# Contraction matmuls placed between the groups of triple products, GpSimd left with gathers only, the last chunk's rows transposed one unit ahead

### Which function is being tuned?

```python
def _cin_layer(X, prev_x, W, b):
    x_i = jnp.einsum('bmd,bhd->bmhd', X, prev_x).reshape(bsz, m * h, d)
    return jnp.einsum('oc,bcd->bod', W, x_i) + b[None, :, None]

prev_x = e
for W, b in ((W0, b0), (W1, b1)):
    x_i = _cin_layer(e, prev_x, W, b)
    cin_outs.append(x_i.sum(axis=2))
    prev_x = x_i
z = jnp.concatenate(cin_outs, axis=1)
h = jnp.concatenate([z, dense_ctx], axis=1)
h = jnp.maximum(h @ W_top1 + b_top1, 0.0)
h = jnp.maximum(h @ W_top2 + b_top2, 0.0)
y = h @ W_top3
```

### What was edited?

Four things are rearranged, and nothing is computed otherwise.

1. TensorE in chunks 1 to 3: the contraction of chunk q - 1 is cut into 15 parts instead of 4, and one part follows each group of triple products (none behind the first group of a chunk). The row transposes of the unit two ahead move from before the quarter of the contraction to the end of the step.
2. The same in chunk 0 with the weight matmuls: one or two rows x follow each group.
3. GpSimd's products and its part of the fold go to VectorE. The fold raises its counter after each pair of shifts, so that the first coefficient transposes can start before it is done.
4. The four units of the last chunk are transposed one unit ahead instead of two: behind group 3 of the unit before, ahead of that group's part of the contraction. ScalarE and VectorE make their `xx` and gram copies and their products behind both of their copies of groups in that step.

```diff
-        W_PARTS = [(16, 17, 19, 21), (21, 22, 24, 26), (26, 28, 30, 32)]
+        W_PARTS = [(16, 17, 18, 19, 21), (21, 22, 23, 24, 26), (26, 27, 29, 30, 32)]
...
         def transpose_coef(pe, n):
-            if n == 0:
-                pe.wait_ge(fold_step, 2)
-            if n == HALF // 4:
-                pe.wait_ge(fold_step, 3)
-                pe.wait_ge(pool_step, 2)
+            if n < HALF and n % 4 == 0:
+                pe.wait_ge(fold_step, 2 + n // 4)
...
         def copy_coef(eng, copy, n):
             if n == COPIER.index(COPIER[n]):
-                eng.wait_ge(fold_step, 3)
-                eng.wait_ge(pool_step, 2)
+                eng.wait_ge(fold_step, 1 + SHIFTS)
...
-            for n, w, wc, tc, first, end in CIN[len(CIN) * part // 4:len(CIN) * (part + 1) // 4]:
+            for n, w, wc, tc, first, end in CIN[len(CIN) * part // parts:len(CIN) * (part + 1) // parts]:
...
+        def late(unit):
+            return unit[0] == CHUNKS - 1
...
         @block.gpsimd
...
-                    if g == FOLD_AT:
-
-                        products(pool, 0, 3, 1, 0)
-                        products(pool, 0, 3, 1, 1).then_inc(pool_prod, 1)
-                        pool.wait_ge(u_pairs, M)
-                        pool.wait_ge(u_cross, M)
-                        fold_first(pool, POOL_SHIFTS, pool_step)
-                        pool.wait_ge(pool_step, 1)
-                        fold_second(pool, POOL_SHIFTS, pool_step)
...
         @block.tensor
...
+            for s, at_x in enumerate(W_PARTS):
+                for v in range(4):
+                    t_group(pe, 0, s, v)
+                    weights(at_x[v], at_x[v + 1])
...
                 for v in range(4):
                     t_group(pe, q, s, v)
-                if ahead[2]:
+                    if v == 3 and ahead[1] and late(ahead[1]):
+                        transpose_rows(pe, *ahead[1])
+                    if s + v > 0:
+                        cin(pe, q - 1, last_at, 4 * s + v - 1, 4 * UNITS - 1)
+                if ahead[2] and not late(ahead[2]):
                     transpose_rows(pe, *ahead[2])
-                cin(pe, q - 1, last_at, s)
...
         @block.scalar
...
                     act_copy_t(act, q, t_at, s, 2 * g)
-                    if ahead[1]:
+                    if ahead[1] and not late(ahead[1]):
                         act_gram(act, *ahead[1], g)
-                if ahead[2]:
+                if ahead[1] and late(ahead[1]):
+                    for g in range(2):
+                        act_xx(act, *ahead[1], g)
+                        act_gram(act, *ahead[1], g)
+                if ahead[2] and not late(ahead[2]):
                     act_xx(act, *ahead[2], 0)
                     act_xx(act, *ahead[2], 1)
...
         @block.vector
...
-            fold_first(dve, DVE_SHIFTS, fold_step)
+            fold_first(dve, range(2 * SHIFTS), fold_step)
             dve.wait_ge(fold_step, 1)
-            fold_second(dve, (0, SHIFTS), fold_step)
-            fold_second(dve, [s for s in DVE_SHIFTS if s % SHIFTS], fold_step)
+            for i in range(SHIFTS):
+                fold_second(dve, (i, SHIFTS + i), fold_step)
...
                     dve_copy_t(dve, q, t_at, s, 2 * g + 1)
-                    if ahead[1]:
+                    if ahead[1] and not late(ahead[1]):
+                        products(dve, *ahead[1], g)
+                for g in range(2):
+                    if ahead[1] and late(ahead[1]):
                         products(dve, *ahead[1], g)
```

More of the change, by code:

```diff
@@ L130, in build @@
         fold_step = sem("fold_step")
-        pool_step = sem("pool_step")
-        pool_prod = sem("pool_prod")
         coef_tr = sem("coef_tr")
@@ L148, in build @@
         COPIER = [n % 3 // 2 for n in range(V_GROUPS)]
-        DVE_SHIFTS, POOL_SHIFTS = range(0, 6), range(6, 8)
-        FOLD_AT = 6 * TILES + 2
         def wait(eng, s, n):
@@ L250, in act_gram, with products @@
             act.activation(dst, src, ACT.Copy).then_inc(gram_ready, 1)
-        def products(dve, q, s, g, part=None, first=0):
+        def products(dve, q, s, g, part=None):
             u = UNITS * q + s
             p, x, x0 = prod[2 * (s % 2) + g], xx[s % 2], g * SUB // 2 * 2 * M
-            if part in (None, first):
+            if part in (None, 0):
                 dve.wait_ge(xx_ready, 2 * u + g + 1)
@@ L360, in build, with cin @@
         CIN += [(ACC, coef, i * O, (i if i < PAIRS else COLS - 1) * CHUNK, i == 0, i == VCOLS - 1) for i in range(VCOLS)]
-        def cin(pe, c, t_at, part):
+        def cin(pe, c, t_at, part, parts):
             if part == 0:
@@ L432, in _ @@
             pe.wait_ge(fills_ready, 1)
-            for s, (x0, x1, x2, x3) in enumerate(W_PARTS):
-                t_group(pe, 0, s, 0)
-                t_group(pe, 0, s, 1)
-                weights(x0, x1)
-                t_group(pe, 0, s, 2)
-                weights(x1, x2)
-                t_group(pe, 0, s, 3)
-                weights(x2, x3)
+            for s, at_x in enumerate(W_PARTS):
+                for v in range(4):
+                    t_group(pe, 0, s, v)
+                    weights(at_x[v], at_x[v + 1])
                 transpose_rows(pe, (s + 2) // UNITS, (s + 2) % UNITS)
             for v in range(4):
-                if v == 2:
-                    pe.wait_ge(pool_prod, 1)
                 t_group(pe, 0, 3, v)
@@ L476, in _ @@
             for part in range(4):
-                cin(pe, c, c % 2 * COLS * CHUNK, part)
+                cin(pe, c, c % 2 * COLS * CHUNK, part, 4)
             for n in range(2):
@@ L525, in _ @@
                 piece(pieces, 1)
-            for s, (x0, x1, x2, x3) in enumerate(W_PARTS):
+            for s, at_x in enumerate(W_PARTS):
                 pieces = rows_pieces(0, s + 1)
                 piece(pieces, 2)
-                act_copy_t(act, 0, 0, s, 0)
-                piece(pieces, 1)
-                for x in range(x0, x3):
-                    if x == x1:
-                        act_copy_t(act, 0, 0, s, 2)
-                    pairs(x, x + 1)
-                    piece(pieces, 1)
+                for v in range(4):
+                    if v % 2 == 0:
+                        act_copy_t(act, 0, 0, s, v)
+                    pairs(at_x[v], at_x[v + 1])
+                    piece(pieces, v % 2)
             for v in range(4):
@@ L611, in _ @@
                 cross_copies(W_ROWS + n, W_ROWS + n + 1)
-            for s, (x0, x1, x2, x3) in enumerate(W_PARTS):
-                products(dve, 0, s + 1, 0, 0)
-                dve_copy_t(dve, 0, 0, s, 1)
-                cross_copies(x0, x1)
-                products(dve, 0, s + 1, 0, 1)
-                cross_copies(x1, x2)
-                products(dve, 0, s + 1, 0, 2)
-                if x3 < M:
-                    products(dve, 0, s + 1, 1, 0)
-                dve_copy_t(dve, 0, 0, s, 3)
-                if x3 < M:
-                    cross_copies(x2, x2 + 1)
-                    products(dve, 0, s + 1, 1, 1)
-                    cross_copies(x2 + 1, x3)
-                    products(dve, 0, s + 1, 1, 2)
-                else:
-                    cross_copies(x2, x2 + 1)
-                    products(dve, 0, s + 1, 1, 2, first=2)
-                    cross_copies(x2 + 1, x3)
+            for s, at_x in enumerate(W_PARTS):
+                for v in range(4):
+                    if v % 2 == 1:
+                        dve_copy_t(dve, 0, 0, s, v)
+                    cross_copies(at_x[v], at_x[v + 1])
+                    products(dve, 0, s + 1, v // 2, v % 2)
+                    if v % 2 == 1:
+                        products(dve, 0, s + 1, v // 2, 2)
             dve.wait_ge(u_pairs, M)
             dve.wait_ge(u_cross, M)
-            fold_first(dve, DVE_SHIFTS, fold_step)
+            fold_first(dve, range(2 * SHIFTS), fold_step)
             dve.wait_ge(fold_step, 1)
-            fold_second(dve, (0, SHIFTS), fold_step)
-            fold_second(dve, [s for s in DVE_SHIFTS if s % SHIFTS], fold_step)
+            for i in range(SHIFTS):
+                fold_second(dve, (i, SHIFTS + i), fold_step)
             copies = [n for n in range(V_GROUPS) if COPIER[n] == 1]
```

### What does the profiler show before the change?

The page is one execution under the profiler, slowest core; times in us unless marked ns, Lnnn a source line. Parts: engine busy times, 40 slices in busy tenths (PEclk is TensorE's granted clock), DMA queues, the critical chain, the costliest instruction groups (busy, mean ns, idle before and its releaser), DMA issues.

```text
span 254.6 us, 10809 instructions
## 1 busy us (share of the span) xinstructions
PE 210.3 (83%) x5049; PEld 173.7 (68%) x5049; DVE 127.1 (50%) x194; ACT 84.4 (33%) x159; POOL 149.7 (59%) x142
## 2 busy tenths in 40 slices
PE   6897699499307988899987979879798897999995
PEld 6664567377207878688785967759687786899541
DVE  0559387636940767367576393764838641000000
ACT  2575447255202871124223232233413310100141
POOL 4778788877799778777778787787870000000000
PEclk9999999859955997999999999999999997999999
DMA  6811111111810111111111111111110000000000
GB/s 210 298 26 21 31 28 22 20 30 28 279 39 3 22 24 23 32 27 26 28 23 31 24 31 28 23 32 24 32 28 8 5 5 3 0 3 0 0 0 0
DMA packets 6564, 9.66 MB, mean 38 GB/s; under 512 B 2804, under 2 KB 3256, under 8 KB 6520
## 3 DMA queue, kind: packets, MB, share of 16 engines
q0 software_dynamic: 4096, 4.20, 8.6%
q1 hardware_dynamic: 2136, 4.19, 4.8%
q10 hardware_dynamic: 288, 0.59, 0.7%
HBM read 8.97 MB, written 0.00 MB: 35 GB/s over the span
## 4 chain that ended last, share of the span: by engine, by line
POOL 54%; PE 24%; issue 16%; DMA 2%; ACT 1%; DVE 1%; POOLq 0%; DVEq 0%
POOL rows L413 51%; PE psum L371 14%; PE psum L212 3%; PE psum L491 3%; PE psum L482 3%; POOL t_sb L306 2%; POOL prod L261 2%; DMA rows<-table,idx 1%; DMA t_sb<-ids 1%; ACT t_sb L229 1%; PE psum L193 0%; POOLq L53 0%; PE psum L474 0%; DVE t_sb L226 0%; ACT prod L576 0%
## 5 line engine op out<-in xcount | busy, mean ns | idle before, releaser
L413 POOL DMA_INDIRECT rows<-table,idx x128 | 139.8, 1092 | 40.6 <-issue 38.4
L212 PE MATMUL psum<-prod,xx 64*32 64x77 f32 x4096 | 64.8, 240 | 23.7 <-POOL prod L261 12.2
L261 DVE TENSOR_TENSOR prod<-xx 128x1024 f32<-128x1024 f32 x62 | 73.6, 1218 | 7.2 <-ACT xx L241 4.5
L212 PEld LDWEIGHTS psum<-prod,xx 64*32 64x32 f32 x4096 | 51.5, 108 | 37.1 <-issue 17.5
L371 PE MATMUL psum<-t_sb,coef 128*128 128x128 f32 x552 | 66.0, 280 | 2.8 <-issue 2.8
L371 PEld LDWEIGHTS psum<-t_sb,coef 128*128 128x128 f32 x552 | 64.5, 196 | 3.3 <-issue 3.1
L229 ACT ACTIVATE t_sb<-psum 128x616 f32<-128x616 f32 x34 | 23.3, 684 | 79.2 <-PE psum L212 79.2
L226 DVE COPY t_sb<-psum 128x616 f32<-128x616 f32 x30 | 23.9, 797 | 47.8 <-PE psum L212 47.6
L292 ACT ACTIVATE t_sb<-psum 128x276 f32<-128x276 f32 x32 | 20.7, 648 | 19.0 <-PE psum L280 18.9
L241 ACT ACTIVATE xx<-psum 128x512 f32<-128x512 f32 x32 | 17.5, 595 | 22.5 <-PE psum L193 22.5
L280 PE MATMUL psum<-w0p_sb,w_sb 128*128 128x276 f32 x64 | 22.0, 427 | 2.4 <-DVE w0p_sb L592 1.1
(11 more groups left out here) (33 smaller groups left out, 95.6 us busy)
## 6 DMA issues: line engine op xcount, KB each, us to landing
rows<-table,idx POOLq DMA_INDIRECT x128
w_sb<-w1t SPq DMA_DIRECT2D x3, 512.0 KB, 7.5
w_sb<-top SPq DMA_DIRECT2D x2, 512.0 KB, 5.3
t_sb<-w0x ACTq DMA_DIRECT2D x1, 512.0 KB, 4.8
w0x_sb<-w0g SPq DMA_DIRECT2D x1, 512.0 KB, 3.8
w_sb<-w1t SPq DMA_DIRECT2D x1, 384.0 KB, 5.3
t_sb<-w0p SPq DMA_DIRECT2D x1, 276.0 KB, 4.9
w_sb<-w1t SPq DMA_DIRECT2D x1, 128.0 KB, 4.7
```

Source lines behind the costliest of these rows:

```text
L212: last = pe.matmul(bank(TG + 2 * (v % 2) + r, n * COLS, COLS, 32 * (2 * e + k), M), xx[s % 2][D * r:D * (r + 1), x:x + M], prod[2 * (s % 2 ...
L261: last = dve.tensor_tensor(at(p, e * COLS, [[2 * COLS, SUB], [HALF, SHIFTS], [1, HALF]]), at(x, x0, [[M, SUB], [0, SHIFTS], [1, HALF]]), a ...
L413: pool.indirect_dma_start(rows[:, c:c + D], None, table[:, :], bass.IndirectOffsetOnAxis(ap=idx[:, g:g + 1], axis=0))\
```

### How fast was the old version?

| | |
|---|---|
| device time, median of 3 runs | 256.73 us (256.48 to 258.63) |
| the profiled execution | 256.46 us, its span 254.6 us |
| PE busy | 210.3 us, 83% of the span |
| PEld busy | 173.7 us, 68% |
| POOL busy | 149.7 us, 59% |
| DVE busy | 127.1 us, 50% |
| ACT busy | 84.4 us, 33% |
| gathers (line 413) | 128, mean 1092 ns, 139.8 us busy |
| groups of triple products (line 212) | 4096 matmuls, 64.8 us busy, 23.7 us of idle time before them |
| contraction (line 371) | 552 + 64 matmuls, 66.0 + 9.5 us busy |
| pair products on DVE (line 261) | 62 of 1218 ns |
| copies to t_sb | ACT 34 of 684 ns, DVE 30 of 797 ns |

### What did the forecast say?

GpSimd's gathers bound the kernel to about 183 us, then TensorE alone. Late units on TensorE reach the dense layers at 199.4; with 36.1 behind, 235.5; slow clock 4.5 and 1.9 on top give 242 us, range 234 to 250.

### What happened to the run time?

Faster: a run takes 3.5% less time than it did.

The changed kernel takes 248.26 us (median of 10 runs, 246.69 to 249.80). The kernel before, run beside it, takes 257.37 us (10 runs, 255.82 to 261.56). The ratio is 0.965, with a 95% interval of 0.962 to 0.969: faster by 3.5%. The forecast was 242, with a range of 234 to 250.

A forecast was written before the change was run, and what follows sets the result against it.

The forecast's parts named there:

- rival of waits or more slow stretches: TensorE's waits inside groups stay, 1.2 us a step, or slow stretches come twice over: 247 to 252 us, chance 0.20.
- GpSimd gathers only: Gathers behind the 50th come 8.6 us earlier net, at most 9.44, as VectorE takes the products and fold.
- rival in which the fold stops the gathers: No gather runs during VectorE's fold and added products, 11 us worse than taken: about 253 us, chance 0.04.
- The fold itself: VectorE's fold takes 10.7 us, ends near 76 us, is covered by the gathers and costs nothing.
- Contraction between the groups: Chunk loop on TensorE: same work, a step of 8.1 us, and the 9.7 us of waits inside groups gone.
- the step of 4 x (0.83 + 1.19) = 8.1 us: TensorE's chunk loop: four groups of 0.83 us, each with a fifteenth of the contraction, 1.19 us.
- Last chunk one unit ahead: Late transposes: 3.9 us to the next group, four TensorE holes of 2.1 us, 12.0 us behind the last transposes.
- step that books 25.6 - 12.0 = 13.6 us: TensorE work from last transposes to first dense matmul falls from 25.6 to 12.0 us, a gain of 13.6 us.
- The clock: Half clock behind TensorE's holes and a row wait: three slow stretches, 4.5 us; bounds none and 15 us.
- No change: TensorE alone bounds the loop at its old pace with the holes on top; within 1%, chance 0.03.
- Gathers as the bound of the end: Rows of (3,3) at 184.2 us decide the end and the clock holds: 234 us (233 to 237), chance 0.18.
- Slower: Holes keep TensorE's clock at half through the loop's end: 257 us with 13 slow pieces, 263 with 17; chance 0.03.

The follow-up runs named there:

- with quarters: Changed kernel with the contraction back in quarters behind the transposes, late transposes kept: 247.48 us, ratio 0.962 to the kernel before.
- filled holes: Changed kernel plus eight matmuls nobody reads behind each late unit's transposes and part of the contraction: 243.68 us, ratio 0.943 to the kernel before.
- rows two ahead: Changed kernel with only part 4 undone, all rows transposed two units ahead: 241.88 us, ratio 0.940 to the kernel before.

### Why was the prediction right, and where it was wrong?

The direction and the range held. The time was 6 us too low: 248.26 us lies above the forecast's own band (237 to 247), in that of the rival of waits or more slow stretches (247 to 252). Neither of that rival's two causes alone makes the difference; most of it is a step priced too low. And the fourth part, which I took for the largest gain, is a loss. The prediction's sum against the profile of the changed kernel:

| start of | predicted | measured |
|---|---|---|
| transposes (2,3) | 140.65 | 139.54 |
| transposes (3,0) | 156.2 | 156.81 |
| transposes (3,1) | 165.8 | 170.18 |
| transposes (3,2) | 176.6 | 183.07 |
| transposes (3,3) | 187.4 | 194.53 |
| first dense matmul | 199.4 | 208.99 |
| span | 235.5, with the clock 240.0 | 245.2 |

The 5.2 us between the spans are: -1.1 for (2,3), which came earlier; +10.7 in the stretch from there to the dense layers (69.45 against 58.75); -4.5 that had been set aside for the clock; and +0.1 behind.

*GpSimd gathers only: right in kind, the size by luck of this execution.* Predicted 8.6 us, measured 9.05 here. But over the eleven profiles of kernels with this part shown or named here the last gather started between 179.23 and 186.50 us, 183.6 on the mean, against 190.26 and 191.19 in the two of before: 7 us on the mean. A single profile's gather times carry that scatter: against the first profile of before the gain runs from 3.8 to 11.0 us, and my upper bound was 9.44. The rival in which the fold stops the gathers falls: from 62.03 to 70.83 us, inside the fold, seven started. They stretch (1.96 us for one) but don't stand still, so the exclusion that the Trainium skill states ("SBUF — State Buffer", Who interferes with whom), for one instruction at a time, is not seen here as a standstill over the whole fold. I had put the whole stretch of 1.27 us down to VectorE. But DMA loads of other data ran beside those gathers: in the slice of some 6 us that holds most of the fold's first half, the DMA engines moved 279 GB/s before and 264 now, and 39 or less in the next one. Behind the loads, with the fold still running, four gathers took 70.83 - 65.64 = 5.19 us, 1.30 each against the 1.25 without any of it; the two ahead of them took 3.61. Which of the two stretches a gather was not tried apart.

*The fold itself: right in cost.* It took 10.29 us (10.7 predicted) and ended at 71.3 instead of 76, since it began earlier. It was covered as predicted: at 116.84 and 127.86 us TensorE waits for gathered rows again (0.42 and 2.21 us).

*Contraction between the groups: waits right, the step mis-sized.* The waits inside groups are nearly gone from the chunk loop. Of the 13.7 us for "issue" 8.6 are the four holes and 4.1 one wait in chunk 0; in the loop one of 0.37 us is left, beside 0.73 inside a part of the contraction. Over all profiles with the contraction between the groups there are at most three in the loop, 1.8 us in all, and with quarters ten come back. The rival in which they stay falls. That instruction supply is their cause was not shown: the queue's 39 packets are the same, and only the placing was tried. (With the weight loads of the contraction counted too, the spread demand is 149 instructions in 2 us, not 138.) One row speaks for it. The 4.09 us wait ahead of 67.55 us stands inside a group, in the one step whose four groups still follow each other, and in a slice (61.3 to 67.4 us) in which the DMA engines, whose queues the instruction queue is one of the earlier trace rows, were busy for 7 tenths, against 1 to 2 in the slices beside it. All twelve profiles with part 3 have it, 2.0 to 4.1 us long. No run moved those loads away. **The term that failed is the step of 4 x (0.83 + 1.19) = 8.1 us:** step (2,2) took 149.32 - 140.13 = 9.2 us. From 150.16 to 151.47 us a part of ten rows takes 1.31 us, not 1.19, and one of twelve 1.54 (207.45 to 208.99). Groups take 0.83 or 1.06 us (from 151.47 and from 153.61 us, start to start). With no slow clock at all (filled holes) the stretch took 64.17 - 58.75 = 5.4 us more than my sum: about 3.0 for the 19 parts outside the holes, 2.1 for the 24 groups (0.55 of it one wait inside a group), and 0.3 for the four paths. I had priced a part from a run of 38 matmuls and a group from the single one among weight matmuls.

*Last chunk one unit ahead: the holes right, their worth wrong.* 3.9 us from transposes to group were predicted and 3.98 measured; four holes of 2.1 predicted, 1.99 and three of 2.21 measured; 12.0 us behind the last transposes, measured 14.46 with a slow piece and 12.78 without. What failed is the step that books 25.6 - 12.0 = 13.6 us as a gain at the end, three quarters of it said not to depend on the gathers. The work is the same, and the late order only delays the transposes: rows that were there by about 184.8 us were used at 194.53. Contraction between the groups alone leaves 18.56 us behind transposes at 186.82. I compared the late order with the old kernel, and never with the changed kernel without it. That comparison is 241.88 against 246.81 us: part 4 costs 4.9 us. The prediction's own prices would have shown it. Without part 4 the rows of (3,3) at 184.2 us, 0.6 of transposes and two steps of 8.1 give 201.0 us for the first dense matmul, against 199.4 with it: a gain of 1.6 us, less than the 4.5 us set aside for the clock, four of whose five places are the holes. The right direction comes from parts 1 to 3, some 15 us (257.21 to 241.88); part 4 takes back a third of that.

*The clock: right in kind, a little low here.* Three slow pieces of 1.5 us were taken; four, 5.6 to 6.3 us in all, were found in this execution, and one in the other. The TensorE page of the Trainium skill ("TensorE: Matmul & The Clock Gate", HAM oscillation — how this bites in real kernels) describes a kernel that pays with half clock behind its waits again and again. These runs agree: with the holes filled no slow piece follows a hole in either profile, and the kernel was 3.1 us faster with work that nobody needs.

*The other rivals.* No change: the terms did not fail together. Gathers as the bound of the end: not in the changed kernel, where no late unit waits for rows, but in the one with rows two ahead, where the transposes of (3,1) to (3,3) wait 0.99, 1.41 and 1.24 us for them. Its profiled execution took 243.38 us and not the 234 of that rival, above all since 18.56 us and not 12.0 stand behind the last transposes. Slower: four slow pieces, not thirteen.

### What carries over to other kernels?

When a change moves a stage later to shorten what stands behind it, look up when that stage's input is there; if it is there long before, the engine only idles elsewhere, and the order to compare with is the new kernel without the move. To leave little behind the last input, weight the work that is free to move to the front instead. A hole on TensorE can cost more by the piece at half clock that follows some holes than by its own length: here filling the holes gave back 3.1 of 4.9 us, though the groups behind them started no earlier.

### What was unexpected of the hardware?

- **A change of stream on TensorE has a price.** Parts of the contraction between groups take 0.64, 0.87, 1.09, 1.31 and 1.54 us for 4, 6, 8, 10 and 12 rows of matmuls (start to start, the rows above, for a long run of 0.116 each): 0.11 us per row and about 0.2 us for each part, whatever its size. Fifteen parts, 15 x 0.2 + 154 x 0.11 = 20 us, cost about 2 us more than one run of 154 x 0.116 = 17.9. For three chunks that is some 6 us, against about 9 us of waits inside groups that are gone. What makes the 0.2 us was not tried.
- **Idle work can pay.** 32 matmuls that nobody reads, 7.8 us of TensorE time in holes, made the kernel 1.3% faster.
- **Gathers scatter.** The same instructions in chunk 0 brought the 49th gather to 70.83 us in one execution and to 75.37 in another.
